# Rescaling of the Sturm rows, the grid comparison, and the order of the Householder steps in an eigendecomposition inside a larger kernel

## The edit

In the eigenvalue passes the block's scale `sc` is formed from the powers of two rows further back, beside the last row, and is multiplied onto x minus d (`xds`) for the next block's first row. The multiplication of the block's last row by `sc` now runs beside that row instead of before it. The signs of a block are marked ready two rows into the next block. TensorE adds minus d into PSUM first (`less_d`), for the first four blocks before the points are there, and x second (`plus_x`). Of the four comparisons of the 4096 counts three are made by ScalarE, as a sum of signs.

In the Householder steps the small VectorE operations are in another order in each of the blocks; the last block has one reciprocal less (`QS`); in the first block ScalarE is released by a semaphore of the reciprocal, and VectorE no longer waits for that result ahead of the sign. The panel's transposes stand ahead of the dot products of the step and no longer wait for that step's own column.

```diff
@@ tridiagonalise, TensorE
                         product()
+                        if ends_panel(m):
+                            if tiles: pe.wait_ge(ax_read,products(m))
+                            transposed(m//PANEL-1)
                         if update_tile(m): updated(*update_tile(m))
                         pe.wait_ge(dp_ready,m)
                         nc.tensor.matmul(dots(m),ones[:],dp[:],start=True,stop=True).then_inc(dot_ps,1)
...
                         product()
+                        if ends_panel(m): transposed(m//PANEL-1)
                         if update_tile(m): updated(*update_tile(m))
...
-                    if m>=PANEL and m%PANEL==0:
-                        pe.wait_ge(ub_ready,m)
-                        transposed(m//PANEL-1)
@@ tridiagonalise, ScalarE
                     if b==0:
-                        act.wait_ge(h_ready,m)
+                        act.wait_ge(r_ready,m)
                         nc.scalar.activation(s[:,u,T2:T2+1],NG[:,0:1],ACT.Identity,scale=s[:,u,R:R+1],bias=s[:,u,Y:Y+1]).then_inc(t2_ready,1)
-                        act.wait_ge(t2_ready,m)
+                        act.wait_ge(h_ready,m); act.wait_ge(t2_ready,m)
...
-                    if new_rows and m>=SEP: rows_copied(m//PANEL-1)
+                    if new_rows and SEP<=m<TAIL+PANEL: rows_copied(m//PANEL-1)
...
+                    if m>TAIL and m%PANEL==0: rows_copied(m//PANEL-1)
@@ tridiagonalise, VectorE
                         if b==0:
-                            multiply(2); inverse(); after("R"); sign(); multiply(3)
-                            by_dots(); by_rows(); add_product(); corrections("cc"); reflector()
+                            multiply(2); inverse(); sign(); multiply(3)
+                            by_rows(); by_dots(); add_product(); corrections("cy"); reflector()
                             column_of_A(); matrix_times_x(); denominator()
                         elif b==1:
-                            multiply(3); sign(); by_rows(); inverse(); by_dots(); twice_norm()
-                            corrections("cy"); shift(); add_product(); column_of_A(); reflector(); matrix_times_x(); denominator()
+                            multiply(3); inverse(); sign(); by_dots(); twice_norm(); by_rows()
+                            shift(); add_product(); corrections("cc"); reflector(); column_of_A(); matrix_times_x(); denominator()
                         else:
-                            multiply(2); inverse(); sign(); twice_norm(); by_rows(); shift(); by_dots()
-                            reflector(); corrections("cy"); denominator(); column_of_A(); matrix_times_x()
+                            multiply(2); inverse(); sign(); by_rows(); twice_norm(); by_dots(); shift()
+                            corrections("cy"); reflector(); column_of_A(); matrix_times_x(); denominator()
...
-                        by_rows(); inverse(); sign(); twice_norm(); by_dots(); corrections("cy"); shift()
-                        reflector(); column_of_A(); matrix_times_x(); denominator()
-                        mark("Qs",nc.vector.reciprocal(col(QS),col(S_))); y_below(); inverses()
-                        after("ym"); x_by_shift(col(QS))
+                        by_rows(); inverse(); sign(); twice_norm(); by_dots(); shift(); corrections("cy")
+                        reflector(); denominator(); column_of_A(); matrix_times_x()
+                        inverses(); y_below()
                         v.wait_ge(u_ready,m)
+                        if ends_panel(m): v.wait_ge(gt_ps,m//PANEL)
                         nc.vector.tensor_scalar(XG[:,sl,G_+slot(m)],V[:,sl,i],col(T0),None,ALU.mult).then_inc(ub_ready,1)
-                        x_scaled(); y_scaled(col(QS)); last="yq"
+                        x_by_shift(col(Q))
+                        after("ym"); y_scaled(col(Q)); x_scaled(); last="xt"
@@ eigenvalues, TensorE
-                    for h in range(4): shifted(h)
+                    for h in range(4): plus_x(h)
...
-                        if h+4<BLOCKS: shifted(h+4)
+                        if h+4<BLOCKS: less_d(h+4); plus_x(h+4)
...
-                with pe.Fori(1,SWEEPS+1) as s: sweep(s)
+                pe.wait_ge(grid_copied,1)
+                for h in range(4): less_d(h)
+                with pe.Fori(1,SWEEPS) as s:
+                    sweep(s)
+                    for h in range(4): less_d(h)
+                sweep(SWEEPS)
@@ eigenvalues, ScalarE
+                act.wait_ge(grid_copied,1)
+                for g in range(NT-1):
+                    if g: act.wait_ge(gsum,g)
+                    nc.scalar.activation(kept_rows[:],crow[:],ACT.Sign,bias=k_half[:,g:g+1],scale=-1.0,accum_out=gacc[:,g:g+1]).then_inc(gsum,1)
@@ eigenvalues, VectorE
+                            if u==0 and first:
+                                r.inc(nc.vector.tensor_tensor(both(xp[:]),both(p),xd_of(h,u),ALU.mult))
+                            elif u==0:
+                                v.wait_ge(swp,max(p_at,xds_at))
+                                r.inc(nc.vector.tensor_tensor(xp[:],end,xds[:],ALU.mult))
...
+                            else:
+                                v.wait_ge(swp,pw_at)
+                                r.inc(nc.vector.tensor_tensor(sc[:],pw[:,0],pw[:,1],ALU.min))
...
                             r.inc(nc.vector.tensor_tensor(poly[:,h%2,u+1],xp[:],ep[:,u%2],ALU.add))
                             p_at=r.at()
-                        v.wait_ge(swp,pw_at)
-                        r.inc(nc.vector.tensor_tensor(sc[:],pw[:,0],pw[:,1],ALU.min))
-                        v.wait_ge(swp,r.at())
-                        if h>=1: v.wait_ge(signed,s*BLOCKS+h)
-                        r.inc(nc.vector.tensor_tensor(poly[:,(h+1)%2,0],poly[:,h%2,BLK],sc[:],ALU.mult))
-                        p_at=r.at()
+                            if u==0 and not first:
+                                r.inc(nc.vector.tensor_tensor(poly[:,h%2,0],end,sc[:],ALU.mult))
...
+                            elif u==2 and not first:
+                                mark_rows()
...
+                        v.wait_ge(swp,sc_at)
+                        if not last:
+                            v.wait_ge(xd_ready,s*BLOCKS+(h+2))
+                            r.inc(nc.vector.tensor_tensor(both(xds[:]),xd_of(h+1,0),both(sc[:]),ALU.mult))
...
-                for g in range(NT):
-                    link(nc.vector.tensor_scalar(cmp[:],crow[:],k_index[:,g:g+1],None,ALU.is_le))
-                    link(nc.vector.tensor_reduce(nb[:,g:g+1],cmp[:],AX.X,ALU.add))
+                g=NT-1
+                link(nc.vector.tensor_scalar(cmp[:],crow[:],k_index[:,g:g+1],None,ALU.is_le))
+                k.inc(nc.vector.tensor_reduce(nb[:,g:g+1],cmp[:],AX.X,ALU.add))
+                v.wait_ge(gsum,NT-1)
+                link(nc.vector.tensor_scalar(nb[:,0:NT-1],gacc[:,0:NT-1],0.5,P*GRID/2.0,ALU.mult,ALU.add))
```

More of the change, by code:

```diff
@@ L148, in update_tile, with ends_panel @@
     return (p,t) if m%PANEL>=update_from(p) and t<NT else None
+def ends_panel(m): return m>=PANEL and m%PANEL==0
 def products(m):
@@ L178, in tridiagonalise @@
         A=(A0,A1_)
-        Y,R,H,T2,N2_,S_,T0,Q,KAP,KAPH,QS=range(11)
+        Y,R,H,T2,N2_,S_,T0,Q,KAP,KAPH=range(10)
         with nc.Block() as block:
@@ L287, in _ @@
                     act.wait_ge(u_ready,m)
+                    if wide and ends_panel(m): act.wait_ge(gt_ps,m//PANEL)
                     if wide: nc.scalar.activation(XG[:,sl,U_],V[:,sl,i],ACT.Copy,scale=s[:,u,T0:T0+1]).then_inc(ub_ready,1)
@@ L354, in inverse @@
                         v.wait_ge(root,m)
-                        mark("R",nc.vector.reciprocal(col(R),col(Y)))
+                        ins=nc.vector.reciprocal(col(R),col(Y))
+                        if b==0: ins.then_inc(r_ready,1)
+                        else: mark("R",ins)
                     def sign():
@@ L393, in matrix_times_x @@
                     def matrix_times_x():
-                        if wide: after("Ax")
+                        if wide and tiles: v.wait_ge(ax_read,products(m))
+                        elif wide: after("Ax")
                         else: v.wait_ge(Ax_ps,products(m))
@@ L548, in _, with less_d, plus_x @@
             def _(pe):
-                def shifted(h):
+                def less_d(h):
                     xd=XD[h%4]
-                    nc.tensor.matmul(xd,ident[:],pts[:].unsqueeze(1).broadcast_to([P,2*BLK,GRID]),start=True,stop=False)
                     rows=neg_d[:].rearrange("p (a u) -> p a u",u=BLK)[:,h:2*BLOCKS-h:2*BLOCKS-1-2*h,:]
-                    ins=nc.tensor.matmul(xd.rearrange("p (d u) k -> p d u k",d=2),ident[:],rows.unsqueeze(3).broadcast_to([P,2,BLK,GRID]),start=False,stop=True)
-                    ins.then_inc(xd_ready,1)
+                    nc.tensor.matmul(xd.rearrange("p (d u) k -> p d u k",d=2),ident[:],rows.unsqueeze(3).broadcast_to([P,2,BLK,GRID]),start=True,stop=False)
+                def plus_x(h):
```

(40 more changed lines are left out.)

42 lines of the change are left out of this document (30 added, 12 removed).

## The computation

```python
def _L0_gnn_ref(features, A, W1, b1, W2, b2):
    deg = jnp.sum(A, axis=0) + jnp.sum(A, axis=1) - jnp.diagonal(A)
    d_inv_sqrt = jnp.where(deg > 0, jax.lax.rsqrt(deg), 0.0)
    L = jnp.diag(deg) - A
    L_norm = d_inv_sqrt[:, None] * L * d_inv_sqrt[None, :]
    _, U = jnp.linalg.eigh(L_norm)
    agg = jnp.einsum('mn,bnd->bmd', U.T, features)
    h = jax.nn.relu(agg @ W1 + b1)
    out = h @ W2 + b2
    return jnp.einsum('nm,bmd->bnd', U, out)
...
h = jnp.maximum(_layernorm(x), 0.0); x = x + _L0_gnn_ref(h, adj, ...)   # spectral layer
h = jnp.maximum(_layernorm(x), 0.0); x = x + _L1_gnn_ref(h, adj, ...)   # graph layer and LSTMs
h = jnp.maximum(_layernorm(x), 0.0); x = x + _L2_gnn_ref(h, adj, ...)   # graph layer, batch norms
h = jnp.maximum(_layernorm(x), 0.0); x = x + _L3_gnn_ref(h, adj, ...)   # masked attention
```

## Where the time went without the edit

| | before |
|---|---|
| median time | 5398.45 us |
| time of the profiled execution | 5396.48 us |
| its span | 5394.8 us |
| VectorE (DVE) busy | 3915.1 us, 73% |
| TensorE (PE) matmuls busy | 3495.0 us, 65% |
| ScalarE (ACT) busy | 1587.0 us, 29% |
| Householder steps, first to last start of L318 | 58.6 to 2330.5 us |
| eigenvalue passes, L630 from first to last | 2362.0 to 3223.9 us |
| VectorE busy in 2600 to 3200 us | 541.33 of 600 us |
| granted TensorE clock, 700 to 2000 us | 0.50 |
| granted TensorE clock, 2600 to 3200 us | 0.79 |

### Profiler output for the unedited kernel

How to read it: one execution, slowest core, us unless ns; L and a number is a source line. 1 busy time by engine, 2 the same in 40 slices (tenths; PEclk the granted TensorE clock), 3 DMA queues, 4 the chain that set the end, 5 groups by cost and what they waited for, 6 DMA issues and landing times. The chain is left out here.

```text
span 5394.8 us, 59748 instructions
## 1 busy us (share of the span) xinstructions
PE 3495.0 (65%) x10777; PEld 2194.7 (41%) x10777; DVE 3915.1 (73%) x24175; ACT 1587.0 (29%) x5422; POOL 51.0 (1%) x82
## 2 busy tenths in 40 slices
PE   4766667777766678864766664410547877885757
PEld 3555555566555577731222222200323333322334
DVE  7888888888899988888988899999433222214354
ACT  2444443333333333321222220000011253324454
POOL 0000000000000000000000000000000000000000
PEclk6555555555555555567877776655679998997889
DMA  0000000000000000000000000000020000000000
GB/s 8 1 1 1 1 1 1 1 1 1 1 1 1 1 1 1 1 1 0 1 0 1 0 0 0 1 0 0 0 54 0 0 0 0 0 0 0 0 12 20
DMA packets 14127, 15.74 MB, mean 3 GB/s; under 512 B 571, under 2 KB 10214, under 8 KB 13798
## 3 DMA queue, kind: packets, MB, share of 16 engines
q1 hardware_dynamic: 13798, 12.48, 0.8%
HBM read 8.28 MB, written 4.19 MB: 2 GB/s over the span
## 5 line engine op out<-in xcount | busy, mean ns | idle before, releaser
L227 PE MATMUL ps<-dot_parts,ones 128*128 128x2 f32 x766 | 224.9, 363 | 440.1 <-DVE dot_parts L400 440.1
L227 PEld LDWEIGHTS ps<-dot_parts,ones 128*128 128x128 f32 x766 | 192.1, 312 | 614.6 <-DVE dot_parts L400 614.6
L210 PE MATMUL ps<-ident,vectors 128*128 128x128 f32 x1148 | 342.4, 436 | 110.8 <-DVE vectors L452 110.8
L1337 PE MATMUL ps<-h_features,WihT 128*128 x504 | 295.6, 747 | 49.9 <-ACT gates_skip L1368 27.2
L584 ACT ACTIVATE sturm_signs<-sturm_products,sign_bias 128x576 bf16<-128x576 f32 x160 | 123.9, 774 | 689.0 <-DVE products_mark L640 689.0
L275 ACT ACTIVATE refl<-ps,tiny 128x1 f32<-128x1 f32 x511 | 133.4, 261 | 536.7 <-PE ps L220 350.0
L352 DVE CUSTOM_DVE_ANT_0 products<-ps,UT 128x511 f32<-128x511 f32 (+58 forms) x589 | 257.6, 479 | 34.0 <-PE ps L210 30.9
L630 DVE TENSOR_TENSOR sturm_products<-x_times_p,e_times_p 128x64 f32<-128x64 f32 x1280 | 279.5, 218 | 0.0
L613 DVE TENSOR_TENSOR x_times_p<-sturm_products,ps 128x64 f32<-128x64 f32 x1120 | 247.0, 221 | 38.2
L352 DVE CUSTOM_DVE_ANT_0 products<-ps,U 128x499 f32<-128x499 f32 (+62 forms) x559 | 239.6, 470 | 23.6 <-PE ps L210 21.1
L551 PE MATMUL ps<-points,ident 128*128 128x512 f32 x320 | 214.4, 759 | 64.1 <-DVE points_mark L599 64.1
(11 more groups left out here) (498 smaller groups left out, 9126.4 us busy)
## 6 DMA issues: line engine op xcount, KB each, us to landing
out_dram<-x SPq DMA_DIRECT2D x16, 256.0 KB, 2.3
adj<-in_adj_dram SPq DMA_DIRECT2D x1, 1024.0 KB, 5.6
l2w_in<-in_L_gnn_W_dram SPq DMA_DIRECT2D x2, 128.0 KB
Wqkv<-in_L_gnn_Wqkv_dram SPq DMA_DIRECT2D x1, 192.0 KB
L_gnn_W<-in_L_gnn_W_dram SPq DMA_DIRECT2D x2, 64.0 KB
L_gnn_Wg<-in_L_gnn_Wg_dram SPq DMA_DIRECT2D x2, 64.0 KB
x<-in_x_dram SPq DMA_DIRECT2D x4, 0.5 KB
L_gnn_Wo<-in_L_gnn_Wo_dram SPq DMA_DIRECT2D x1, 64.0 KB
```

Of the source, the lines that this page charges most:

```text
L210: ins=nc.tensor.transpose(XR[:,t*P:(t+1)*P],XG[:,t,X_:X_+1].broadcast_to([P,P]),ident[:])
L227: nc.tensor.matmul(dots(m),ones[:],dp[:],start=True,stop=True).then_inc(dot_ps,1)
L1337: ins=nc.tensor.matmul(shaped(bank(u,g)),WihT[:,(p-1)*4+g,:],nodes(j*2+u,s),start=True,stop=s==0)
```

## A guess before measuring

Both stages were taken as bound by one chain of dependent VectorE operations. Eigenvalue terms of 50 us and Householder terms of about 65 us summed to 115 us, discounted a little: 5290 us, range 5250 to 5330.

## Measured

Run time went down by 2.4%.

The changed kernel takes 5265.98 us (median of 4 runs, 5264.83 to 5266.77) against 5397.31 us of the kernel before: the ratio is 0.9757, 95% interval 0.974 to 0.9774, and 131.3 us are gone. The time lies in the predicted range, 24 us under the predicted value.

What follows compares the result with a forecast made beforehand.

Steps and rivals of the forecast that it cites:

- Panel ends: Householder steps: VectorE waits 34.0 us in 63 panel ends for transposes; moved into TensorE's idle time, about 28 us go.
- Last block: Last Householder column block: the update will wait for the dots alone, not the last scaled column; 0.14 us a step, 18 us.
- First block: First Householder column block: loses a stall of about 0.08 us, 10 us in all.
- Third block: Third Householder column block: loses about 0.09 us, 10 us in all.
- second block: Second Householder column block: gains next to nothing.
- Sturm blocks: Eigenvalue blocks: 0.74 us between blocks becomes about 0.41 us, next rows pay 0.15 us; net 0.17 us times 160, 27 us.
- Grid comparison: Four grid comparisons, 27.4 us: three on ScalarE at about 4.5 us each leave 13.5 us, so 13 us go.
- turns between passes: Starts of the 5 passes: half the x minus d matmuls move ahead, 8 us; last block's signs marked earlier, 2 us.
- The rival: Eigenvalue blocks: later signs make VectorE wait 0.8 us times 160, eating all gain, ending at 5410 us; chance of slower 0.03.
- The discount taken for new waits: Whole kernel: the 115 us sum is lowered a little, since pieces were added as if nothing new waited.

Runs made afterwards that it cites:

- the moved wait: The changed kernel with VectorE's wait for the next block's x minus d moved into the block's fourth row: 5269.4 us, ratio 0.9764.
- the last Sturm run: The changed kernel with VectorE's waits for x minus d and for the signs placed on operations that wait for nothing else: 5250.13 us, ratio 0.9731.

## Afterwards

### Why the prediction was right in its direction and its range, and where its terms missed

The main cause of the measured 131 us is that the chain of small VectorE operations in the 511 Householder steps became shorter, above all by waits that were dropped, filled or ended earlier: with that stage's changes alone the kernel took 5307.9 us, 88.7 us less, and in the traces the four column blocks are 92.8 us shorter. The other 38.7 us lie in the eigenvalue passes.

- **Panel ends, forecast 28 us: right.** The step was that VectorE waited 34.0 us in 63 panel ends for TensorE's transposes, and that these would fit into TensorE's idle time. With the transposes moved alone the Householder stage was 29.4 us shorter, and the wait was gone from VectorE's idle time. The kernel as a whole gained 23.7 us in that run, since the eigenvalue passes, though not edited, took 5.7 us more; the cause of that is open.
- **Last block, forecast 18 us: right place, size too small, and its end state not quite reached.** The step was that the new x waits for the last scaled column and will wait for TensorE's dot products alone, 0.14 us earlier a step. With the old operations put back in that block it took 25.5 us more, 0.20 to 0.24 us in most steps. The new x started 0.25 us behind the dots before and starts 0.05 us behind them now. It still follows the last scaled column, 0.104 us behind its end in both kernels, but that column ends so early that the dots would let x start only 0.01 us sooner. Of the 0.20 us, 0.14 us come from starting the last column earlier, which is the size forecast, and 0.06 us from its being the scaled x, which is 0.15 us long where the scaled y is 0.21 us; this second part was not in the sum.
- **First block, forecast 10 us: the term that was most mis-sized.** It gave 31.9 us in the trace; 8.1 us of that are panel ends, as the moved transposes alone showed, so 23.8 us are left. The stall at the sign cost 0.14 us a step and not 0.08 us, about 18 us over the block, by the rows; and the correction that waits for ScalarE's shift had a stall of its own in half of the steps, which I did not see: from 60 to 790 us of the trace before, VectorE's idle time ahead of that correction (L371) shows a wait for ScalarE of 1.5 us in 9 of 124 steps. With only the old order of the two corrections put back the block was 7.1 us longer. That ScalarE is released earlier was changed together with the dropped wait, and no run separates the two.
- **Third block, forecast 10 us, second block next to nothing: near in size.** They gave 13.6 us and 0.2 us, after the panel ends (6.0 and 7.1 us) are taken off. Which of the reordered operations gave them was not tested.
- **Sturm blocks, forecast 27 us: too large, 11.4 us.** The step was a net 0.17 us a block: 0.74 us between the last row's addition and the next block's first product become 0.41 us, and the next rows pay 0.15 us more. The next rows did pay 0.15 to 0.16 us. The term that was mis-sized is the 0.41 us: it measured 0.45 us in the unrolled first pass, where the block gained 0.15 us, and about 0.54 us in the four looped passes, where it gained 0.06 us. What was left out there is the cost of two waits. VectorE's wait for the next x minus d now stands in the dense boundary. In the looped passes a register addition with the wait for the scale stands ahead of the scaling, which starts 0.207 us behind the last row's addition instead of 0.135 us. The first product of a block waits for the signs and, in a separate instruction, for its own input; it starts 0.187 us behind the operation before it, and 0.132 us with the wait for the signs moved away. With both waits on operations that wait for nothing else, the looped block fell from 4.773 to 4.644 us, the distance across the boundary, from addition to addition, from 0.931 to 0.789 us, and the five passes took 17.9 us less.
- **Grid comparison and turns between passes, forecast 13, 8 and 2 us: right.** The four comparisons took 11.7 us instead of 27.4 us, 15.7 us less. The 4096 columns took ScalarE 3.71 us and not 4.5 us; that figure was too high, and it does not follow from 0.774 us for 576 columns either, which scaled alone gives 5.5 us. The waits for x minus d at the start of a pass fell from 3.87 to 2.17 us after the grid and to 1.22 us in the other three turns, so TensorE's turn of the loop was not late; the first pass, which the forecast of five passes counted as a gain, waited 5.01 us instead of 3.87 us. That makes 8.6 us. The rest of the turns gave about 2 us.
- **The rival, signs marked later so that VectorE waits 0.8 us a block: did not happen.** The looped block is 4.77 us long where it was 4.83 us, so no such wait stands in it.

Two errors, 28 us too little in the Householder stage and 16 us too much in the Sturm blocks, partly cancelled; that the total came within 24 us of the forecast is in part luck. The discount taken for new waits was right for one stage and wrong for the other.

For VectorE operations of 128x64 elements the traces here show these distances: a next one that waits for no result starts 0.14 us later, one that waits for the result 0.25 us. For this kernel they decide, and not the number of operations: the changed Sturm block has 29 operations instead of 28 and is still shorter, and most of the gain came from waits that were filled or dropped.

### What to carry to other kernels

In a chain of short dependent operations, count the distances from start to start and look for waits between operations that overlap: in the first column block there were 0.14 us of such a stall in every step and 0.16 us in half of them, while the idle time before the sign (L358) names no wait at all and that before the correction (L371) 1.5 us in 9 of 124 steps. Where an operation waits for its input and for a second semaphore, look which of the two stands in a separate wait instruction: here the wait for the input cost 0.06 us (0.187 against 0.132 us, the first product of a block) and 0.07 us (0.595 against 0.526 us, the moved wait), the wait for something long ready nothing (0.853 and 0.852 us). The two waits of the last Sturm run, on operations that wait for nothing else, cost nothing, also where the threshold is computed in the loop (0.789 us across the boundary, looped and unrolled). Comparing the same code unrolled and looped in one trace showed the cost here (0.853 and 0.931 us). The transposes at the end of a panel need only old data, and moved to where TensorE idles they gave 29.4 us in the stage: look for such work of another engine.

### What the runs showed of the hardware that was not expected

- No VectorE operation in the trace of the changed kernel has more than one wait in its record (17494 have one, 6699 none). Where the Sturm block's text gives an operation two, the second stands in a separate wait instruction of 21 ns ahead of it (150 at the first product of a block, 31 at the scaling in the first pass, 155 at the fifth row's product with the wait moved), and at the looped scaling in the addition for the threshold (124). Where the separate instruction waited for VectorE's own result, the operation started later: 0.595 us instead of 0.526 us for a row of three operations, in the unrolled pass too, and 0.853 us against 0.789 us for the boundary between blocks. Where it waited for a semaphore that was long ready it cost nothing (0.853 us with it, 0.852 us without). In the last column block the new x has the costly kind in both kernels: the instruction starts 0.038 us behind the end of the last scaled column, and the new x 0.066 us behind the start of that instruction in seven of eight steps. No run took it away.
- The addition that computes a threshold in a register added 0.078 us to the same boundary (0.931 us looped, 0.853 us unrolled) when it carried another wait; placed ahead of an operation without another wait it added nothing (0.789 us in all passes).
- With the transposes moved alone, the looped Sturm passes, unchanged in text and order, were 0.038 us a block slower (4.872 against 4.834 us), by a longer boundary in about every fourth block. This stays open.
